# Macaron transformer on one core: masks moved between engines, pad writes on two queues, constant products at the seams

## What was changed

The causal masks of the first scores leave TensorE: VectorE adds them in fused reductions, now for both query tiles, and the second tile's keys are one product of 256 columns. The band masks of the second scores become four products of a quarter array, as the causal ones were. The pad writes are split between the queues of SyncE and ScalarE with one semaphore for each expert, and the next expert phase waits for them at its first loads. `idle_products` multiplies constants into a bank that nobody reads: at the start of attention phases 2 and 6, after the projections of their first two sequences, between their first units, and at the end of attention, routing and most expert phases.

```diff
-            self.first_pieces[1:] = [(1, 0, P, P), (1, P, P, 2 * P)]
+            self.first_pieces[1:] = [(1, 0, 2 * P, P)]
...
+def idle_products(nc, c, ps, count):
+
+    for _ in range(count):
+        nc.tensor.matmul(ps, c.idb[:, :], c.mask[:, 0:512], start=True, stop=True)
...
-    def pad(self, nc, sp, t):
-
-        sp.wait_ge(self.padrow_ready.sem, self.padrow_ready.after(0))
+    def pad(self, nc, eng, engine, t, experts):
+
+        eng.wait_ge(self.padrow_ready.sem, self.padrow_ready.after(0))
...
-        for e in range(EXPERTS):
-            sp.dma_start(self.c.rows[bass.ds(rows[e], P), :], t["pads"][e * P:(e + 1) * P, :]).then_inc(
-                self.padded.sem, 16)
-
-    def settle(self, sp):
-
-        sp.wait_ge(self.padded.sem, self.padded.after(0))
+        for e in experts:
+            eng.dma_start(self.c.rows[bass.ds(rows[e], P), :], t["pads"][e * P:(e + 1) * P, :]).then_inc(
+                self.c.padded[e], 16)
...
# attention and routing, SyncE; and after ScalarE's last body
-            blocks_of.pad(nc, sp, t)
-            blocks_of.settle(sp)
+            blocks_of.pad(nc, sp, mybir.EngineType.SP, t, range(0, EXPERTS, 2))
+            blocks_of.pad(nc, act, mybir.EngineType.Activation, t, range(1, EXPERTS, 2))
...
# first_maximum
-                        at = kind.first_at[qt]
-                        if kind.causal and qt == 0:
-                            for h in range(2):
-                                nc.vector.tensor_tensor_reduce(masked[:, h, :], first_ps[:, h, 0:P], c.after[:, :], 1.0,
-                                                               -BIG, ALU.add, ALU.max, m[:, 0, h, u:u + 1])
-                        else:
-                            ins = nc.vector.reduce_max(m[:, qt, :, u], first_ps[:, :, at:at + kind.keys[qt][1]], AX)
+                        at, count = kind.first_at[qt], kind.keys[qt][1]
+                        for h in range(2):
+                            ins = nc.vector.tensor_tensor_reduce(
+                                masked[:, h, at:at + count], first_ps[:, h, at:at + count], c.steps[:, P * (1 - qt):2 * P],
+                                1.0, -BIG, ALU.add, ALU.max, m[:, qt, h, u:u + 1])
...
-            def quarters():
+            def quarters(kind):
...
-                        out = second_ps[to, h, :].rearrange("p (b q) -> p b q", b=2)[:, :, 0:P]
-                        nc.tensor.matmul(out, c.idb[rows, rows], spread(c.halves[rows, low, :], 2, 1), start=True,
-                                         stop=False)
+                        if kind.causal:
+                            out = second_ps[to, h, :].rearrange("p (b q) -> p b q", b=2)[:, :, 0:P]
+                            opening = spread(c.halves[rows, low, :], 2, 1)
+                        else:
+                            out, opening = second_ps[to, h, 0:kind.width], c.sides[rows, low, :]
+                        nc.tensor.matmul(out, c.idb[rows, rows], opening, start=True, stop=False)
...
# first
-                if kind.causal:
-                    for h in range(2):
-                        nc.tensor.matmul(first_ps[:, h, 2 * P:3 * P], c.idb[:, :], c.after[:, :], start=True, stop=False)
...
# second
-                if kind.causal:
-                    quarters()
-                if kind.band:
-                    masks(kind, second_ps, MASK_AT[kind.name][1])
+                if not kind.full:
+                    quarters(kind)
...
# attention, TensorE
+            if n > 0:
+                idle_products(nc, c, pv_ps, 20)
             for i in bodies:
                 for u in range(8):
                     if alive(i - 2):
                         first(i - 2, u)
+                    if n > 0 and (i == 2 or i == 3 and u < 6):
+                        idle_products(nc, c, pv_ps, 2)
...
                         project_qk(i)
                         project_v(i)
+                        if n > 0 and i < 2:
+                            idle_products(nc, c, pv_ps, 20 - 10 * i)
...
+            pe.wait_ge(pv_taken.sem, pv_taken.after(items - 1))
+            idle_products(nc, c, pv_ps, 22)
...
# routing, TensorE, at its end
+            idle_products(nc, c, c.ps[:, 3, :], 20)
...
# expert phase, SyncE, ahead of a block's load
+                    if b - shared < E:
+
+                        sp.wait_ge(c.padded[b - shared], 16)
...
# expert phase, TensorE, at its end
+            if not shared:
+                idle_products(nc, c, up_ps[(blocks - 1) % 2][0], 18)
```

More of the change, by code:

```diff
@@ L160, in allocate @@
     c.mask = sb("mask", [P, MASKS], BF16)
-    c.after = sb("after", [P, P], BF16)
+    c.steps = sb("steps", [P, 2 * P], BF16)
     c.halves = sb("halves", [P, 2, P], BF16)
+    c.sides = sb("sides", [P, 2, 320], BF16)
     c.mhalf = sb("mhalf", [P, 4], F32)
@@ L280, in load_behind @@
     if i == 5:
-        sp.dma_start(c.after[:, :].bitcast(U16), t["after"]).then_inc(c.biases, 16)
+        sp.dma_start(c.steps[:, :].bitcast(U16), t["steps"]).then_inc(c.biases, 16)
         sp.dma_start(c.halves[:, :, :].bitcast(U16), t["halves"]).then_inc(c.biases, 16)
+        sp.dma_start(c.sides[:, :, :].bitcast(U16), t["sides"]).then_inc(c.biases, 16)
         sp.dma_start(c.pick[:, :].bitcast(U16), t["pick"]).then_inc(c.biases, 16)
@@ L745, in __init__ @@
         self.padrow_ready = ph.count("padrow_ready", 1)
-        self.padded = ph.count("padded", 16 * E)
+        c.padded = [ph.nc.alloc_semaphore(f"padded{e}_{ph.n}") for e in range(E)]
     def fill(self, nc, dve):
@@ L782, in fill @@
         table.end()
-    def pad(self, nc, sp, t):
-        sp.wait_ge(self.padrow_ready.sem, self.padrow_ready.after(0))
+    def pad(self, nc, eng, engine, t, experts):
+        eng.wait_ge(self.padrow_ready.sem, self.padrow_ready.after(0))
         _, rows = nc.values_load_multi_w_load_instructions(
-            self.c.padrow[0:1, 0:EXPERTS], engines=[mybir.EngineType.SP], min_val=0, max_val=SPARE - P,
+            self.c.padrow[0:1, 0:EXPERTS], engines=[engine], min_val=0, max_val=SPARE - P,
             skip_runtime_bounds_check_because="a region's last free slot lies before the spare blocks")
-        for e in range(EXPERTS):
-            sp.dma_start(self.c.rows[bass.ds(rows[e], P), :], t["pads"][e * P:(e + 1) * P, :]).then_inc(
-                self.padded.sem, 16)
-    def settle(self, sp):
-        sp.wait_ge(self.padded.sem, self.padded.after(0))
+        for e in experts:
+            eng.dma_start(self.c.rows[bass.ds(rows[e], P), :], t["pads"][e * P:(e + 1) * P, :]).then_inc(
+                self.c.padded[e], 16)
 class Run:
@@ L830, in attention_phase @@
         prob = ph.sb("prob", [P, 4, 2, 512])
-        masked = ph.sb("masked", [P, 2, P], BF16)
+        masked = ph.sb("masked", [P, 2, 3 * P], BF16)
         oT = ph.sb("oT", [P, GROUPS, SEQ])
@@ L1302, in first @@
                         ins = nc.tensor.matmul(first_ps[:, h, at:at + count], c.q[half, r, u, qt * P:(qt + 1) * P],
-                                               c.k[half, r, u, lo:lo + count], start=kind.full, stop=kind.full or at + count == kind.first_width)
+                                               c.k[half, r, u, lo:lo + count], start=not kind.band, stop=not kind.band or at + count == kind.first_width)
                 ins.then_inc(first_done.sem, 1)
@@ L1617, in moe_phase @@
         staged = [ph.count(f"staged{w}", 1) for w in range(ups)]
+        ph.sems.extend(c.padded)
         block = ph.block()
@@ L1737, in _ @@
             pe.wait_ge(c.weights, 16 * (SEQS + layer * SEQS))
-            pe.wait_ge(c.biases, 16 * (3 * (1 + CHUNKS) + 4))
+            pe.wait_ge(c.biases, 16 * (3 * (1 + CHUNKS) + 5))
             pe.wait_ge(c.shared_weights, 16)
@@ L1898, in lay_out @@
         i["L0_ffn_gate_b"], np.arange(8, 0, -1).astype(f32), tri8.ravel(), (np.arange(8) * REGION).astype(f32)),
-        floor, pads, over_partitions((np.arange(TILES) * P).astype(f32), np.arange(72).astype(f32))], axis=1)
+        floor, pads, over_partitions(np.concatenate([[-1], np.arange(1, TILES) * P]).astype(f32), np.arange(72).astype(f32))], axis=1)
     col = np.stack([i["L0_ffn_ln1_g"], i["L0_ffn_ln1_b"], i["L0_ffn_bq"][turn], i["L0_ffn_bk"][turn],
@@ L1910, in lay_out @@
                            band(0, 0, 160, P).T, band(96, P, 160, P).T], axis=1)
+    steps = np.concatenate([np.zeros((P, P)), causal], axis=1)
     halves = np.stack([np.concatenate([causal.T[HALF * low:HALF * low + HALF]] * 2) for low in range(2)], axis=1)
+    seen = mask[:, 2 * P + 320:]
+    sides = np.stack([np.concatenate([seen[HALF * low:HALF * low + HALF]] * 2) for low in range(2)], axis=1)
     def thirds(x):
@@ L1946, in lay_out @@
         "b0": biases, "idf": ident, "idb": half(ident),
-        "pick": half(pick.reshape(P, FF)), "tri": half(q[:, None] < q[None, :]), "mask": half(mask), "after": half(causal), "halves": half(halves), "qpos": half(qpos), "kpos": half(kpos),
```

(1 more changed line is left out.)

## The program it belongs to

```python
x = x + 0.5 * L0_ffn(layernorm(x))   # full attention of 16 heads, then top-1 of 8 experts
x = x + L0_attn(layernorm(x))        # causal attention with ALiBi
x = x + 0.5 * L0_ffn(layernorm(x))
x = x + 0.5 * L1_ffn(layernorm(x))   # top-2 of 8 experts, and shared experts
x = x + L1_attn(layernorm(x))        # attention in a band of 64 keys
x = x + 0.5 * L1_ffn(layernorm(x))   # x: 16 sequences x 256 tokens x 128, float32
```

## The kernel as it stood

| what | value |
|---|---|
| median of three runs | 2149.62 us (2144.97 to 2149.75) |
| the profiled execution's own time | 2142.42 us |
| span of the profile | 2140.6 us |
| mean granted TensorE clock | 0.931 |
| PE busy / VectorE busy / ScalarE busy | 1779.0 / 1329.4 / 1063.3 us |
| band stage, 1640 to 1660 us: PE / VectorE busy | 19.17 / 17.29 us |
| causal masks of `first`, L1296, 128x128, x256 | 37.1 us, mean 228 ns |
| band masks, L1284, 128x320, x512 (half of them in `second`) | 118.3 us, mean 314 ns |
| causal quarters of `second`, L1278, 64x64 by 256, x512 | 39.0 us, mean 294 ns |
| causal maxima, L1142, 128x512, x128 | 87.9 us, mean 687 ns |

### Profiler output for the unedited kernel

One profiled execution on the slowest core, in us unless ns is written; L12 is line 12 of the kernel. 1 busy time (PEld: TensorE's weight loads), 2 busy tenths in 40 slices (PEclk: granted clock), 3 DMA queues, 4 the chain that ended last, 5 costly groups with the idle time before them and its releaser, 6 DMA issues. The chain is left out here.

```text
span 2140.6 us, 53252 instructions
## 1 busy us (share of the span) xinstructions
PE 1779.0 (83%) x19256; PEld 1345.2 (63%) x19256; DVE 1329.4 (62%) x4271; ACT 1063.3 (50%) x1898; POOL 814.7 (38%) x1124
## 2 busy tenths in 40 slices
PE   2788875948999888887788979995899995999994
PEld 1354544934666545444787869993355553999994
DVE  4799963226777689885327944444588886234445
ACT  1577762414666677775335634441355553234441
POOL 4455522433232345542345733332245544003331
PEclk7899997968999999998899989997799997999997
DMA  6455521233444434330224311113344431101114
GB/s 142 105 134 130 127 61 45 64 87 98 122 107 112 103 92 111 110 105 13 60 56 125 97 53 49 49 49 93 95 120 125 126 95 48 34 21 50 50 49 137
DMA packets 215881, 184.69 MB, mean 86 GB/s; under 512 B 25393, under 2 KB 190513, under 8 KB 215610
## 3 DMA queue, kind: packets, MB, share of 16 engines
q1 hardware_dynamic: 193144, 148.56, 27.4%
q0 software_dynamic: 13184, 27.42, 4.0%
q10 hardware_dynamic: 9298, 5.31, 0.8%
HBM read 98.71 MB, written 84.62 MB: 86 GB/s over the span
## 5 line engine op out<-in xcount | busy, mean ns | idle before, releaser
L1003 ACT ACTIVATE prob<-ps 128x1024 f32<-128x1024 f32 (+2 forms) x512 | 454.5, 888 | 314.3 <-PE ps L1322 311.6
L1144 DVE TENSOR_REDUCE m<-ps 128x4 f32<-128x1024 f32 (+1 forms) x384 | 416.9, 1086 | 126.8 <-PE ps L1302 123.4
L1726 POOL DMA_INDIRECT outs<-y,x_in x220 | 210.8, 958 | 497.2 <-DVE y L1671 496.6
L1758 PE MATMUL ps<-xT,ws 128*128 128x128 f32 x2896 | 362.6, 277 | 0.8 <-ACT ws L1700 0.8
L1758 PEld LDWEIGHTS ps<-xT,ws 128*128 128x128 f32 x2896 | 350.8, 194 | 3.4 <-issue 1.1
L1653 DVE TENSOR_TENSOR hidT<-sg,ps 128x512 f32<-128x512 f32 x174 | 119.5, 687 | 290.5 <-ACT sg L1680 290.5
L1774 PE MATMUL ps<-w,hidT 128*128 (+1 forms) x2016 | 266.6, 275 | 1.2 <-DVE hidT L1653 1.2
L1340 PE MATMUL ps<-prob,v 128*32 128x256 f32 (+4 forms) x4608 | 248.1, 335 | 0.4
L1774 PEld LDWEIGHTS ps<-w,hidT 128*128 128x128 f32 x2016 | 245.0, 192 | 1.7 <-issue 1.6
L1302 PE MATMUL ps<-k,q 48*128 48x256 bf16 (+2 forms) x2304 | 191.8, 256 | 58.8 <-DVE m L1144 48.7
L1680 ACT ACTIVATE sg<-ps 128x512 f32<-128x512 f32 x174 | 103.9, 597 | 273.6 <-PE ps L1758 273.6
(11 more groups left out here) (300 smaller groups left out, 3123.2 us busy)
## 6 DMA issues: line engine op xcount, KB each, us to landing
parts<-part SPq DMA_DIRECT2D x128, 192.0 KB
q<-parts SPq DMA_DIRECT2D x128, 192.0 KB, 3.5
k<-parts SPq DMA_DIRECT2D x128, 192.0 KB, 4.4
parts<-part SPq DMA_DIRECT2D x128, 128.0 KB
x_in<-rows SPq DMA_DIRECT2D x220, 66.0 KB, 1.9
parts<-part SPq DMA_DIRECT2D x128, 64.0 KB
w<-in_w SPq DMA_DIRECT2D x16, 384.0 KB, 3.6
w<-in_w SPq DMA_DIRECT2D x16, 256.0 KB, 5.2
```

Source lines behind the costliest of these rows:

```text
L1003: nc.scalar.activation(prob[:, unit % 4, :, 0:width], second_ps[:, :, 0:width], ACT.Exp, scale=SCALE).then_inc(exp_done.sem, 1)
L1144: ins = nc.vector.reduce_max(m[:, :, :, u], first_ps[:, :, 0:kind.first_width].rearrange("p h (t k) -> p t h k", t=2), AX)
L1726: nc.gpsimd.indirect_dma_start(out=c.outs[:, :], out_offset=bass.IndirectOffsetOnAxis(ap=x_in[:, i % TURN, D:D + 1].bitcast(I32), axis=0), ...
L1758: ins = nc.tensor.matmul(up[w][:, f * P:(f + 1) * P], weights[:, f * P:(f + 1) * P], xT[:, (i + 1) % 4, :], start=bool(layer), stop=bool(l ...
```

## Measured

Change in run time: -1.3%.

The kernel after takes 2118.82 us (median of 4 runs, 2116.52 to 2121.62) beside 2147.3 us (4 runs, 2143.64 to 2149.75) of the kernel before: ratio 0.9869, 95% interval 0.9848 to 0.9891. It is 28.5 us faster by the medians. The profiled executions differ by 23.4 us in span (2140.6 and 2117.2 us).

The account below looks back on a forecast made before the run. Steady attention was taken as bound by a loop: TensorE's first scores, VectorE's maxima, TensorE's next unit. Gains of 18 + 6 + 8 + 21 = 53 us, less about 4, gave 2101 us, 8 in 10 between 2078 and 2126.

Parts of the forecast that it names:

- high end of 2165 us: Slower case: products at 1.2 GHz, every seam held up 5 us, two 256-wide reductions 0.25 us dearer; chance of slower 0.03.
- Causal stage: Causal attention: dropping the constant products that open a unit saves 0.12 to 0.17 us in each of 128 units, about 18 us.
- its tail: Causal units on VectorE: perhaps 0.05 to 0.1 us lost at the end of the fused reductions.
- Band stage: Band attention: quarter products for second scores save 0.08 us in each of 128 units, 10 us, counted as 6.
- Pads: Four seams: two queues and the wait moved into the next phase gain about 2 us each, 8 us, added products included.
- Clock in the ramps: Starts of attention stages kept at 2.4 GHz: 7 us at the band start and 2 at the causal start.
- Clock in the expert phases: Expert phases kept at 2.4 GHz: 3 us gained in each of four.
- 4 us more for products in the way of real work: Whole kernel: about 4 us taken off the summed gain because constant products get in the way of real work.

## Review

### Why the prediction was right in its direction and too large in its size

The kernel became 28.5 us faster, and no single part is the main cause of it. The seams between attention or routing and the expert phases got shorter because the pad writes left the barrier (the largest part), the ramps (the start of an attention phase, while its pipeline fills) because constant products kept TensorE mostly at its upper clock, and two steady stages because each lost a little TensorE work. Run alone against the kernel before, the pads gave a ratio of 0.9928 (2132.81 us), the constant products 0.9954 (2135.14 us), the band masks as quarters 0.9964 (2140.0 us) and the causal part 0.9972 (2140.51 us). The four shares add up to 1.82%, the whole change has 1.31% (0.9869). The five intervals together are some 0.4% wide to each side (an estimate from the single ones), so the missing half per cent (some 11 us) is barely more than noise. 3.7 us of it are shown by the seams. Another 4.4 us are the 16 full sequences, which the change leaves alone: 255.8 us before, with 10.2 us at the lower clock, and 260.2 us after, with 17.1 us. Whether the parts hinder each other anywhere else stays open.

The forecast was 2101 us with a range of 2078 to 2126 us; 2118.82 us lies within it. The forecast gain of 48.6 us was 1.7 times the measured one. The high end of 2165 us does not follow from the terms given for it: seams 20 us longer and 128 times 0.25 us, less the 18, 6 and 8 us of the other terms, make about 2170 us. Step by step:

- **Causal stage, forecast 18 us, measured 6 us.** The prediction took one of a sequence's eight units, found that TensorE's constant products (0.22 us) stood in the loop of score product, maxima, next score product, and multiplied 0.12 to 0.17 us by 128 units. The two sides of the loop were sized rightly: TensorE's got 0.23 us shorter, VectorE's 0.09 us longer. The step that failed is that every unit is such a unit. The very unit it read is not: TensorE opened the next one 0.69 us after the maxima ended (603.47 to 604.16), when it had computed the projections of another sequence. Of the eight units five got 0.12 to 0.22 us shorter and three 0.05 to 0.11 us longer. In two of the three VectorE is busy with other work (statistics in one, normalisation in the other) when the scores are ready; in the third TensorE now waits 0.2 us for ScalarE's exponential. The pitch, the time from one sequence to the next, fell by 0.50 us, from 15.42 to 14.92 us, not by 1.1 us. With the second tile's maxima in one plain reduction it fell to 14.60 us. So the constant products taken from TensorE are worth 0.82 us of a sequence and not eight times 0.22 us, and the fused reductions give 0.32 us of it back, 0.08 to 0.10 us in four units, which is the size that the prediction gave to its tail. Sixteen times 0.50 us would be 8 us. With the causal part alone TensorE also waited 3.2 us in five waits for the transfer of the row maxima, before 0.3 us in one.
- **Band stage, forecast 6 us, measured 6 to 8 us.** Right by luck, as two errors cancel. The prediction scaled the quarter products' time with their columns and so expected 0.08 us less for each unit; the opening products became 0.12 us shorter (0.26 us instead of 0.38 us), but only four of eight units were shorter for it. With the quarter products alone the pitch of a band sequence fell from 18.04 to 17.57 us. That VectorE's load is what holds the other units, as the prediction had it, is not shown.
- **Pads, forecast 8 us in the whole change, measured 8.0 us** at the four seams of the whole change (46.0 to 38.0 us from the cast of the pad rows to the first tile). The reason was right too: the pad writes on two queues, with their wait in the next phase, give 11.7 us there when nothing else is changed, and the constant products at the end of attention, which end at 347.09 us while the table is ready at 345.6 us, hold the phase open. At the first seam the first load starts 5.74 us after the cast without them and 7.25 us with them. With the products at the ends of attention and routing left out of the whole change, the four seams took 2.3 us less (the kernel 2110.97 us, beside other runs of the kernel before); the prediction had taken off 4 us more for products in the way of real work.
- **Clock in the ramps, forecast 9 us, measured about 12 us** with the constant products alone (4.2 and 1.5 us around the causal start, 3.2 and 3.8 us around the band start). In the window from 440 to 500 us the granted clock went from 0.57 to 0.89, so from mostly 1.2 GHz to mostly 2.4 GHz; TensorE's busy time in it went from 26.3 to 47.5 of 60 us, so the constants fell mostly where it had been idle.
- **Clock in the expert phases, forecast 12 us, measured nothing.** The step that failed is "3 us to each of four expert phases". From first tile to first down product the four phases took 27.2 us before, 27.3 us after and 27.7 us with the constant products alone. In that last kernel TensorE stood idle after the 22 constant products at the end of the first attention phase until the first load landed, from 345.4 to 351.19 us, and the clock was back at 1.2 GHz from 349.4 to 356.2 us; before the change it was there until 356.1 us. In the whole change the first tile came at 350.3 us, still at the upper clock, but 1.2 GHz followed from 351.1 to 358.0 us. The products lifted the clock during a wait.

The Trainium skill bears on two of these points. Its page "TensorEngine Tiling (Array Packing)", section Key Properties, says that tiles operate independently and that changing the tiling mode drains the engine. The trace agrees with the first: four 64x64 products of 256 columns take 0.24 us in the causal stage and four of 320 columns 0.26 us in the band stage. As to the second, the mode changes on both sides of the opening products of the band stage in either kernel, since score products of half the rows stand around them: with full-array masks 0.38 us, with quarters 0.26 us. The 0.12 us between them are near the 0.15 us by which one full-array product of 320 columns starts ahead of the next there, so the columns alone can account for the gain; no run here parts the drain from the columns. Its page "VectorE: DVE Perf Modes", section "Two Vector instructions with no wait between them", says that an operation which also writes out its accumulator is two instructions. The trace agrees: each fused reduction is followed by a read of 0.08 us, and the last of them is the tail that made VectorE's part 1.20 us instead of 1.11 us.

### What to carry to other kernels

Before a saving in a loop is multiplied by the number of turns, list the turns of one whole period: here 0.14 us in one unit became 0.5 us for eight units, since other work of TensorE and VectorE falls into some of them. Constant products that lift the clock paid about 12 us in the ramps into attention, where TensorE idled between pieces of real work; which of those in and ahead of the ramps did it was not tried apart. Ahead of the expert phases, where an idle time of up to 5.8 us followed them, they brought nothing that the traces show and held the first load back by 1.5 us at the first seam. When parts of a change meet at the same seam, forecast the seam with all of them in it, as their gains do not add.

### What the runs showed of the hardware that was not expected

- Four quarter products cost little more for more columns: 64 columns more in each of four products added 0.02 to 0.03 us (0.24 and 0.23 us in the causal timelines, 0.26 us in the band's). A full-array product of 320 columns starts 0.15 us ahead of the next one, so 64 columns take some 0.03 us once (an estimate). The four therefore run side by side and not in pairs; the trace has all four starting within 0.01 us.
- The next instruction on VectorE starts 0.34 us after a fused reduction of 256 elements and 0.21 us after one of 128; two of 256 take as long as a plain one of 512 (0.69 us), apart from the 0.08 us of the last accumulator.
- The lower clock also appears in steady full attention, where TensorE is busy for 16 to 17 of 20 us, for a few microseconds and at other places in each run. The length of the stage goes with it: 16 unchanged full sequences took 253.8 us with 6.8 us at the lower clock, 254.7 and 255.8 us with 10.2 us, 258.7 us with 13.7 us, and 259.6 to 261.5 us with 17.1 us or more. A profile's stages are better compared at equal shares of the lower clock.
